# Keys made with tokens in the rows, an earlier second batch, and products of zeros at both ends of an attention layer

**Trace summary.** The page is one execution under the profiler, slowest core; times in us unless marked ns, Lnnn a source line. Parts: engine busy times, 40 slices in busy tenths (PEclk is TensorE's granted clock), DMA queues, the critical chain, the costliest instruction groups (busy, mean ns, idle before and its releaser), DMA issues.

```text
span 537.2 us, 13060 instructions
## 1 busy us (share of the span) xinstructions
PE 474.8 (88%) x4982; PEld 195.3 (36%) x4982; DVE 418.3 (78%) x755; ACT 403.1 (75%) x861; POOL 286.2 (53%) x451
## 2 busy tenths in 40 slices
PE   1767699999999999999999999999998999998544
PEld 1322223333334434344334344443343444333233
DVE  3658889769888888989898788988989998701575
ACT  2314276578989888698798788988998898989553
POOL 0201108615566678868676689755247978740100
PEclk9855789869999989999999799999999999999865
DMA  4083010057000831020006501101000020110001
GB/s 155 0 189 58 12 41 11 13 132 155 12 13 12 185 75 43 21 61 22 23 14 161 96 12 50 34 13 32 12 14 15 9 54 10 31 40 14 10 0 40
DMA packets 24845, 25.46 MB, mean 47 GB/s; under 512 B 3984, under 2 KB 16400, under 8 KB 24784
## 3 DMA queue, kind: packets, MB, share of 16 engines
q1 hardware_dynamic: 20336, 21.43, 17.0%
q10 hardware_dynamic: 4448, 3.21, 2.5%
HBM read 11.66 MB, written 8.39 MB: 37 GB/s over the span
## 4 chain that ended last, share of the span: by engine, by line
PE 71%; DVE 12%; ACT 8%; issue 4%; POOL 2%; DMA 1%; ACTq 1%; SPq 0%; POOLq 0%; DVEq 0%
PE out_ps L990 26%; PE score_ps L972 16%; PE side_ps L1010 12%; DVE neg_part L1275 6%; ACT probs L1131 5%; PE score_ps L1097 4%; PE side_ps L1082 3%; DVE neg_max L1275 2%; PE side_ps L1097 2%; PE side_ps L1015 1%; PE score_ps L1061 1%; DMA c<-consts 1%; PE side_ps L1050 1%; PE score_ps L1029 1%; ACT o_out L1138 1%
## 5 line engine op out<-in xcount | busy, mean ns | idle before, releaser
L1131 ACT ACTIVATE probs<-score_ps 128x512 f32<-128x512 f32 (+2 forms) x640 | 315.1, 558 | 55.5 <-PE score_ps L972 50.8
L1275 DVE TENSOR_REDUCE neg_part<-side_ps 128x2 f32<-128x1024 f32 (+7 forms) x256 | 241.7, 986 | 37.0 <-PE side_ps L1010 31.2
L990 PE MATMUL out_ps<-probs,v 128*32 128x256 f32 (+1 forms) x2560 | 191.6, 381 | 4.1 <-ACT o_out L1138 2.4
L972 PE MATMUL score_ps<-qs,k 51*128 51x512 bf16 (+2 forms) x640 | 143.6, 377 | 5.3 <-ACT probs L1131 4.7
L1010 PE MATMUL side_ps<-k,qs 48*128 48x512 bf16 (+7 forms) x768 | 133.8, 339 | 16.0 <-DVE neg_part L1275 7.4
L1375 POOL TENSOR_SCALAR_AFFINE_SELECT probs<-probs 128x512 f32<-128x512 f32 x128 | 80.6, 636 | 102.8 <-ACT probs L1131 100.9
L1275 DVE TENSOR_REDUCE neg_max<-side_ps 128x2 f32<-128x128 f32 (+7 forms) x128 | 91.7, 753 | 18.8 <-PE side_ps L1015 17.9
L972 PEld LDWEIGHTS score_ps<-qs,k 51*128 51x128 bf16 x640 | 42.5, 94 | 109.6 <-ACT probs L1131 75.7
L990 PEld LDWEIGHTS out_ps<-probs,v 128*32 128x32 f32 x2560 | 54.7, 110 | 66.5 <-issue 42.9
L1010 PEld LDWEIGHTS side_ps<-k,qs 48*128 48x128 bf16 x768 | 39.3, 95 | 77.4 <-DVE neg_part L1275 24.7
L1015 PE MATMUL side_ps<-sel 64*128 64x64 bf16 x512 | 56.1, 197 | 0.0
(11 more groups left out here) (101 smaller groups left out, 471.5 us busy)
## 6 DMA issues: line engine op xcount, KB each, us to landing
att<-o_out SPq DMA_DIRECT2D x128, 32.0 KB
qs<-q_rows_dram SPq DMA_DIRECT2D x14, 288.0 KB, 5.2
q_rows_dram<-q_parts SPq DMA_DIRECT2D x7, 384.0 KB, 3.9
xres<-x SPq DMA_DIRECT2D x4, 512.0 KB, 4.1
xin<-x ACTq DMA_DIRECT2D x7, 256.0 KB, 3.2
q_rows_dram<-q_parts SPq DMA_DIRECT2D x7, 256.0 KB, 4.7
out<-xn SPq DMA_DIRECT2D x7, 256.0 KB, 2.3
qs<-q_rows_dram SPq DMA_DIRECT2D x12, 96.0 KB, 2.6
```

What stands on the lines that cost most here:

```text
L972: nc.tensor.matmul(take_slot(e, n * width), k[rows, b % 2, kt * P:(kt + 1) * P], queries(b, rows, g, qh, r, n, width), start=True, stop=True)\
L990: last = nc.tensor.matmul(out_ps[32 * j:32 * j + VW, HALF - width + c0:HALF - width + c1], v[:, b % 2, kt, :], probs[:, set_of(end) % P_RI ...
L1131: nc.scalar.activation(probs[:, set_of(e) % P_RING, at:at + n * width], slot_of(e, n * width), ACT.Exp, scale=SCALE).then_inc(slot_done, 1)
L1275: nc.vector.tensor_reduce(out=dst.rearrange("p (a t) -> p a t", a=2)[:, :, t % 8], in_=pair_of(e)[:, :, 0:k1 - k0], axis=mybir.AxisListTyp ...
```

**Old kernel.**

| what | before |
|---|---|
| time, median of 3 runs | 538.41 us (537.38 to 542.35) |
| profiled execution, its own time | 538.9 us |
| its span in the trace | 537.2 us, 13060 instructions |
| TensorE busy (matmul) | 474.8 us, 88% of the span |
| VectorE busy | 418.3 us, 78% |
| ScalarE busy | 403.1 us, 75% |
| GpSimd busy | 286.2 us, 53% |
| mean granted clock of TensorE | 0.913 of full speed |
| chain that ended last, by engine | PE 71%, DVE 12%, ACT 8%, issue 4%, POOL 2% |

**Reference program.**

```python
q = (x @ wq.T).reshape(b, s, H, HD).transpose(0, 2, 1, 3)
k = x @ wk
v = x @ wv
q = _rope(q, cos[None, None], sin[None, None])
k = _rope(k, cos[None], sin[None])
scores = jnp.einsum('bhqd,bkd->bhqk', q, k) / np.float32(np.sqrt(HD))
scores = jnp.where(causal[None, None], -jnp.inf, scores)
w = jax.nn.softmax(scores, axis=-1)
out = jnp.einsum('bhqk,bkd->bhqd', w, v)
out = out.transpose(0, 2, 1, 3).reshape(b, s, d)
return out @ wo.T
...
xr = mu_r * x + (1.0 - mu_r) * x_prev
xk = mu_k * x + (1.0 - mu_k) * x_prev
r = jax.nn.sigmoid(jnp.einsum('btc,dc->btd', xr, W_r))
k = jnp.einsum('btc,dc->btd', xk, W_k)
k_act = jnp.square(jax.nn.relu(k))
out = r * jnp.einsum('btc,dc->btd', k_act, W_v)
...
x = x + _layernorm(_L0_attn_ref(_layernorm(x, axis=-1), ...), axis=-1)
x = x + _layernorm(_L0_ffn_ref(_layernorm(x, axis=-1), ...), axis=-1)
```

**Modification.** The keys are projected with the tokens in the rows, in one pass with the values: 40 columns of weights (k twice for each of the two rotary terms, and v) against each of the eight tiles of 128 tokens. Two rotary products, the sum and the five steps of the split then work on 128 partitions with 128 elements each; the split is all GpSimd's, writes the repeated parts with broadcast copies, and the rows of ones are set once. Eight transposes in bf16 and a copy ("kT") take the place of the six selecting matmuls and of ScalarE's addition of the ones. The parts of q and k change places in the pairs, so that a store of q takes its parts as they lie. In the order, q's projections come before k's, and the second batch's x chain may start with the first maximum. All stores and loads of q rows are issued by SyncE. The constant eps is loaded with the identity instead of the rotary tables. Where the planner's model shows TensorE waiting, ahead of the end of the first pv set and behind the last o_copy, it puts products of zeros ("warm", 128x128 by 128x512 in bf16, into the out_ps bank) in TensorE's queue, as many as fit at 215 ns each into the wait less 300 ns.

```diff
-Q_PARTS = ((0, 0, 3), (3, 1, 2), (5, 2, 1))
-K_PARTS = ((0, 0, 3), (3, 0, 2), (5, 0, 1))
+Q_PARTS = ((0, 0, 3), (3, 0, 2), (5, 0, 1))
+K_PARTS = ((0, 3), (3, 2), (5, 1))
 SIX = 6
...
     return e[0].endswith("_rstd") and e[1] == (0 if e[0] == "x_rstd" else B - 1)
-
-
-def on_act_queue(e):
-
-    return e[1] == 0 and e[0] in ("q_store", "q_load") and e[2] == 1
...
              + [(kind, b, h) for kind in ("x_norm", "xT") for h in range(2)]
-             + [("kp", b), ("qab", b, 0), ("qab", b, 1), ("vp", b)] + [("prepare", 0)] * (b == 0),
-        "k": [("k_split", b, i) for i in range(5)] + [("k_sel", b, h) for h in range(2)],
+             + [("qab", b, 0), ("qab", b, 1), ("kv", b)] + [("prepare", 0)] * (b == 0),
+        "k": [("k_split", b, i) for i in range(5)] + [("kT", b, h) for h in range(2)],
         "q sel": [("q_sel", b, h, i) for h in range(2) for i in range(2)] * (b == 0),
...
         "prepare": lambda: [],
-        "x_load": lambda: [("x_norm", b - 1, e[2])],
+        "x_load": lambda: [("x_norm", b - 1, e[2])] + [("max", 0, 0, X1_AFTER)] * (b == 1),
         "x_stats": lambda: [("x_load",) + own],
...
         "xT": lambda: [("x_norm",) + own] + [(user, b - 1) + n for user, n in PROJECTIONS],
-        "kp": lambda: both + [("k_split", b - 1, 4)],
-        "vp": lambda: both + [last_pv(b - 2, 3, 1)],
+        "kv": lambda: both + [("k_split", b - 1, 4), last_pv(b - 2, 3, 1)],
         "qab": lambda: both + [("q_split", b - 1, e[2], 4)],
...
         return [("pe", 20 + (k1 - k0) / 2.4 + own, 210), ("dve", 70 + 2 * (k1 - k0) / 0.96, 150)]
-    if kind in ("k_split", "q_split"):
+    if kind == "k_split":
+        return [("pool", (250, 600, 250, 450, 350)[e[2]], 80)]
+    if kind == "warm":
+        return [("pe", WARM * e[2], 0)]
+    if kind == "q_split":
         if e[-1] in (1, 3):
...
         return [("dve", 620, 150)] if b == 0 and kind == "q_split" else [("pool", 1220, 80)]
-    if on_act_queue(e):
-        return [("act", time * ACT_ISSUE // SP_ISSUE, tail) for _, time, tail in STEPS[kind]]
     share = 1.0
...
     "g_exp": [EVICT], "g_ln": [EVICT], "g_sum": [("pool", 1270, 80)], "g_out": [EVICT],
-    "kp": [("pe", 1700, 250), ("dve", 1400, 150)], "vp": [("pe", 1800, 250), ("dve", 250, 150)],
-    "k_sel": [("pe", 700, 200), EVICT], "q_sel": [("pe", 800, 200), EVICT], "qab": [("pe", 1800, 250), ("dve", 1200, 150)],
+    "kv": [("pe", 1800, 250), ("dve", 600, 150)], "kT": [("pe", 400, 200), EVICT], "q_sel": [("pe", 800, 200), EVICT], "qab": [("pe", 1800, 250), ("dve", 1200, 150)],
     "q_store": [("sp", 3 * SP_ISSUE, 3700)], "q_load": [("sp", 2 * SP_ISSUE, 4200)],
...
             e = queues[self.choose(heads, queues)].pop(0)
+            if self.idle_bank():
+                n = int((self.ready(e) - self.free["pe"] - WARM_GAP) // WARM)
+                if n > 0 and steps(e)[0][0] == "pe":
+                    out.append(("warm", self.n_warm, n))
+                    self.n_warm += 1
+                    self.take(out[-1])
             self.take(e)
...
         return out
+
+    def idle_bank(self):
+
+
+        return not self.set_free or ("o_copy", B - 1, G - 1, 1) in self.done
...
 EARLY = 200
-AHEAD = {"act": 500, "dve": 0, "pool": 1000, "sp": 200}
+AHEAD = {"act": 0, "dve": 0, "pool": 1000, "sp": 1000}
 ALONE = 100
...
 NEAR, FEED, PV_RANK, SMALL_RANK = 50, 500, 0, 350
-X_GATE, X_FIRST = -2, 0.6
+X_GATE, X1_AFTER = -2, 0
+WARM, WARM_GAP = 215, 300
...
-    if e[0] in ("x_load", "x_stats", "x_rstd", "x_norm", "xT", "kp", "vp", "qab") and e[1] > 0:
-        return int(max(G * (e[1] - 1) + X_GATE, X_FIRST) * len(UNITS))
+    if e[0] in ("x_load", "x_stats", "x_rstd", "x_norm", "xT", "kv", "qab") and e[1] > 1:
+        return int((G * (e[1] - 1) + X_GATE) * len(UNITS))
     return 0
...
         q_parts = sb("q_parts", [P, 3, S], BF16)
-        krot_a = sb("krot_a", [64, HALF])
-        krot_b = sb("krot_b", [64, HALF])
+        krot_a = sb("krot_a", [P, 2 * NT, HD])
+        krot_b = sb("krot_b", [P, 2 * NT, HD])
         krot, krot_rest = krot_a, krot_b
-        k_parts = sb("k_parts", [64, 3, HALF], BF16)
+
+        k_parts = sb("k_parts", [P, NT, P], BF16)
+        warm_src = sb("warm_src", [P, HALF], BF16)
...
         all_sets = [e for e in everything if e[0] == "unit" and last_of_set(e[3])]
+        after_last = min((e[1] for n, e in enumerate(everything) if e[0] == "warm"
+                          and ("o_copy", B - 1, G - 1, 1) in everything[:n]), default=0)
         all_stats = [e for e in everything if e[0].endswith("_stats")]
...
-        k_split_of = (krot_a[:, :], krot_b[:, :], krot[:, :], krot_rest[:, :], [k_parts[:, n, :] for n in range(3)])
+        def k_split_step(engine, i):
+
+            six = k_parts.rearrange("p t (a x) -> p (t a) x", a=2)[:, :, 0:KROWS].rearrange("p u (d c) -> p u d c", c=SIX)
+            copies = [six[:, :, :, c:c + n] for c, n in K_PARTS]
+            first = [part[:, :, :, 0] for part in copies]
+            if i == 0:
+                return engine.tensor_tensor(out=krot[:, :, :], in0=krot_a[:, :, :], in1=krot_b[:, :, :], op=ALU.add)
+            if i == 1:
+                return engine.tensor_copy(copies[0], krot[:, :, :].unsqueeze(3).broadcast_to([P, 2 * NT, HD, 3]))
+            if i == 2:
+                return engine.tensor_tensor(out=krot_rest[:, :, :], in0=krot[:, :, :], in1=first[0], op=ALU.subtract)
+            if i == 3:
+                return engine.tensor_copy(copies[1], krot_rest[:, :, :].unsqueeze(3).broadcast_to([P, 2 * NT, HD, 2]))
+            return engine.tensor_tensor(out=first[2], in0=krot_rest[:, :, :], in1=first[1], op=ALU.subtract)
...
                     queue.dma_start(q_rows_dram[h, :, row:row + n, :],
-                                    q_parts[64 * h:64 * h + 64, part:part + 1, :].broadcast_to([64, n, S]))\
-                         .then_inc(q_stored[h], 16)
+                                    q_parts[64 * h:64 * h + 64, part:part + n, :]).then_inc(q_stored[h], 16)
             else:
...
             sp.dma_start(xin[:, 0:4, :], x[0].rearrange("(t p) d -> p t d", p=P)[:, 0:4, :]).then_inc(x_loaded[0], 16)
-            sp.dma_start(ident, consts[:, C_ID:C_ID + P]).then_inc(ident_loaded, 16)
+            sp.dma_start(c[:, 0:C_COS], consts[:, 0:C_COS]).then_inc(ident_loaded, 16)
             sp.dma_start(w[:, :], weights[:, :]).then_inc(w_loaded, 16)
-            sp.dma_start(c[:, P:C_COLS], consts[:, P:C_COLS]).then_inc(tables_loaded, 16)
+            sp.dma_start(c[:, C_COS:C_COLS], consts[:, C_COS:C_COLS]).then_inc(tables_loaded, 16)
             sp.dma_start(sel[:, :], selectors.bitcast(BF16)).then_inc(sel_loaded, 16)
...
         def _(pe):
-            pe.wait_ge(ident_loaded, 16)
+            pe.wait_ge(warm_set, 1)
...
                     ps = take_slot(e)
+                    if b == 0:
+                        pe.wait_ge(ident_loaded, 16)
                     pe.wait_ge(normed[on_dve(("x_norm", b, h))], upto_either(("x_norm", b, h)))
...
                     last.then_inc(slot_ready, 1)
-                elif kind == "kp":
-                    b = e[1]
-                    ps = take_pair(e)
-                    if b == 0:
-                        pe.wait_ge(w_loaded, 16)
-                    for h in range(2):
-                        pe.wait_ge(slot_done, upto("slot", ("xT", b, h)))
-                    for n, col in enumerate((W_KA, W_KB)):
-                        for h in range(2):
-                            at = 64 * n + 32 * h
-                            last = nc.tensor.matmul(ps[at:at + 32, 0, :], w[:, col:col + 32], xnT[:, half_cols(h)],
-                                                    start=True, stop=True)
-                    last.then_inc(pair_ready, 1)
-                elif kind == "vp":
+                elif kind == "warm":
+                    if e[1] and e[1] == after_last:
+                        pe.wait_ge(o_copied, upto("o_copy", ("o_copy", B - 1, G - 1, 1)))
+                    for _ in range(e[2]):
+                        nc.tensor.matmul(out_ps[:, :], warm_src[:, 0:P], warm_src[:, :], start=True, stop=True)
+                elif kind == "kv":
                     b = e[1]
...
                     for t in range(NT):
-                        last = nc.tensor.matmul(ps[:, 0, t * HD:(t + 1) * HD], xnT[:, t * P:(t + 1) * P],
-                                                w[:, W_V:W_V + HD], start=True, stop=True)
+                        last = nc.tensor.matmul(ps[:, 0, t * KV:(t + 1) * KV], xnT[:, t * P:(t + 1) * P],
+                                                w[:, W_KV:W_KV + KV], start=True, stop=True)
                     last.then_inc(pair_ready, 1)
-                elif kind == "k_sel":
+                elif kind == "kT":
                     _, b, h = e
-                    ps = take_slot(e)
+                    ps = take_slot(e).bitcast(BF16)
                     if b == 0:
                         pe.wait_ge(sel_loaded, 16)
```

(108 more changed lines are left out.)

12 lines of the change are left out of this document (6 added, 6 removed).

**After the run.** New time over old: 0.9644, so faster.

The changed kernel took 519.35 us (median of 4 runs, 517.52 to 521.84) against 537.89 us before: a ratio of 0.9644, 95% interval 0.96 to 0.9689, so 18.5 us less. The ratios in this document leave disturbed executions out on both sides, so one can differ a little from the quotient of its medians. The profiled execution took 518.27 us.

A forecast was written before the change was run, and what follows sets the result against it. TensorE was taken to bound the kernel from about 80 to 500 us, other things where the change acts, VectorE's reductions among them; 538.4 - 6 - 6 - 4 - 2 + 2 = about 522 us, range 511 to 533.

The forecast's parts named there:

- start: Chain of small steps to the first row maximum: eps wait, k projection's place and ScalarE's stores together give about -6 us.
- middle: Key projection and selection on TensorE, 3.2 us per batch; three batches where TensorE bounds: 7.5 us, of which 6 counted.
- end: From 516 to 532 us TensorE is busy 9 us at half clock; zeros holding 2.4 GHz save about 4 us.
- fill: Second batch projected while TensorE waits for maxima, and a clock that doesn't fall there: 2 us, since VectorE bounds that stretch.
- zeros that outlast their gaps: Loss set against the gains: products of zeros running past their waits, together with new orders on every queue, +2 us.
- the wait for eps: At the start, ScalarE's first rstd waits 6.32 us for the large table; eps now comes with the identity, saving about 2 us.
- the place of k's projection: At the start, the k projection (1.94 us) leaves its place ahead of q's, on the chain to the first maximum.
- ScalarE's stores: At the start, ScalarE no longer issues three stores, the last 2.14 us long, between the q selections.
- overshoot: Products of zeros that outlast their gaps, counted with new orders on every queue as +2 us.
- new orders on every queue: Changed order of work on all engines' queues, counted with zeros that outlast their gaps as +2 us.
- The other side that I named: Second batch's VectorE work (about 6 us) delays first maxima, half-clock zeros overrun at both ends: 546 us; slower by over 1% 0.05.

**Why the forecast time was right and its reasons only in part.**

I had forecast 522 us as 538.4 - 6 (start) - 6 (middle) - 4 (end) - 2 (fill) + 2 (zeros that outlast their gaps). It came to 519.35 us, 18.5 us less than before.

**The main cause.** TensorE bounds most of this kernel, and the change gives it back time in an order that keeps it fed and at 2.4 GHz: its mean granted clock is 0.976 of full speed, 0.913 before. In that order, taken out one at a time: the products of zeros at the start are worth 8.5 us (527.8 us without them, the order unchanged), of which 5.4 us are there at the first copy of a finished sum; giving back roughly the key work that TensorE was spared costs 7.3 us (526.67 us). The zeros at the end are worth 3.0 us, measured between two kernels with one common order (535.46 and 532.45 us). These are 18.8 us, near the 18.5 us measured, but that is no proof: nothing says that they must add, and the early second batch and the three steps at the start are not among them. All of it hangs on the order: with every part kept and only the planner's order changed, through one constant from 105 to 106 ns, the kernel took 534.22 us, and 14.9 of the 18.5 us were gone.

**Start, 6 us: near in size, the steps only in part right, and partly luck.** On the path to the first maximum, where I had put the 6 us, 4.3 us were gained: the first scores began at 26.78 us, 31.07 us before. I had put 2 us on the wait for eps, 2 us on the place of k's projection and 2 us on ScalarE's stores. The wait for eps did go, but the transpositions of x began at 10.89 us instead of 10.47 us, since 31 products of zeros stood ahead of them. With these not issued they began at 7.76 us, and the first reduction of a maximum still came 0.24 us later, because TensorE worked at half clock (q's projections took 5.82 us in place of 3.65 us). The stores were worth some 2.6 us: from TensorE's first product that selects q's rows to ScalarE's copy of the result it is 4.1 us with the stores between (26.30 to 30.41 us) and 1.5 us without (24.63 to 26.12 us). The first finished sums are copied 6.2 us earlier, but without the zeros only 0.8 us of that was left. So that 6 us came out there is luck: the zeros, which I had not counted in this term, made it up.

**Middle, 6 us for three batches: the mechanism was right, the size near.** TensorE's key work fell by 2.35 us for each batch (I had said 2.5). With 2.1 us put back into each, the three later batches and the end lost 0.9 + 3.6 = 4.5 us of the 6.4 put in, so time saved on TensorE counted at about 0.7, by one trace of either kernel. Of three times 2.35 us that makes about 5 us.

**End, 4 us: right in kind.** The clock behind the last copy rose from 0.58 to 0.93. The zeros gave 3.0 us there, and the stretch from the last copy to the end shrank by 2.0 us, from 34.8 to 32.8 us.

**Fill, 2 us, and overshoot, 2 us: the failed step.** I held that VectorE bounds the stretch up to 50 us, so that the clock of TensorE there and the early projections of the second batch are worth 2 us together. The run with the start's zeros left out says 5.4 us by the first copy, for the zeros alone. VectorE's reductions each wait for a matmul, which is shorter at full clock (9.81 us of VectorE busy in 10 between 40 and 50 us with the zeros, 7.86 without), and VectorE waited 3.1 us for the second batch's x, 1.5 us with the zeros. The early second batch is worth some 7 us by the fifth copy: that begins at 127.4 and 128.0 us in two orders with the second batch held back, at 119.9 and 120.3 us in two orders with it early. Held back, TensorE waits for rows of maxima of the first batch there (2.9 and 4.5 us), while the DMA engines are busy nearly all the time.

**The term that the sum had no place for is the order.** I had counted "new orders on every queue" inside 2 us. The same parts in another order differ by 14.9 us. What was lost has much the same shape in three traces: waits of 2 to 7 us in one engine's queue, then TensorE busy nearly without a gap at half clock for 10 us and more (205 to 218 us in the other order with all parts kept, 245 to 255 us with the second batch held back, 102 to 116 us in the kernel before, behind the block of the second batch's projections). The changed kernel has none in these places; its own stands at 58 to 75 us. My range, 511 to 533 us, held the time of the order that was found; it would have missed the same change in the other order. So the forecast was right partly by luck, and 0.87 for faster by over 1% was more than the rows carried.

**The other side that I named** (the second batch's work delays the first maxima, and zeros run over their gaps) showed, and was paid back. Behind the second batch's projections, at 50 to 56 us, the clock stood at half from 58 to 75 us, and the second copy began at 89.5 us, against 84.9 us before and 81.2 us with the second batch held back. By the fifth copy that was made good. The first zeros outlast their gap by 3 us, but without any zeros there the first maximum came no earlier. Fewer of them, ending when x is ready at 7.76 us, were not tried.

**What stays open.** Holding the second batch back took 538.89 us in one order and 530.3 us in another, against 519.35 and 534.22 us with it early. That doesn't settle what is left of its 7 us at the end. Other orders of the kernel before were not tried, so it is not known whether its 538 us are a good or a poor draw.

**What to carry to other kernels.**

Where a planner or a scheduler sets the order, an edit is also a new draw of the order: to price a part, keep the order entry for entry and leave only its instructions out, or change nothing but the order and see how far the time moves. In this kernel a short wait of TensorE was dear twice, by itself and by the half clock behind it (some 3 us of waits and then 14 us at half clock, in the order that lost 14.9 us); look for stretches in which it is fully busy at 0.50. Filling early waits with products of zeros can pay even where another engine seems to bound, if that engine waits for each of TensorE's results: here it was worth 5.4 us by the first finished sum. And work moved into a stretch that looks idle is to be followed past it: the early second batch cost 8 us at the second copy and gave 7 us at the fifth.

**What the runs showed of the hardware.**

The row of the granted clock says 1.00 for the first 10 us after the change, but the products of zeros start 0.43 us apart up to 6.92 us and then 3.63 / 17 = 0.21 us apart. So TensorE worked at 1.2 GHz up to 6.92 us and at 2.4 GHz behind that, and the first digits of that row are not to be trusted. The Trainium skill, page "TensorE: Matmul & The Clock Gate", section "Wait — 56ns, not 53.3ns?", gives 426.7 ns and 215.7 ns from start to start for 512 columns at the two levels; the trace agrees with both. The same page, section "Seeing it yourself", warns that the records of the clock have been seen to be unreliable; here the row was wrong for the first 6.92 us.

Products of zeros can hold the clock up: behind the last copy it stood at 0.93 to 0.96 with them and at 0.58 to 0.63 without, with the same chain of work beside them.
